# Routing scores of a product-key FFN: queries stationary instead of keys stationary and transposes

**Trace summary.** How to read it: one execution, slowest core, us unless ns; L and a number is a source line. 1 busy time by engine, 2 the same in 40 slices (tenths; PEclk the granted TensorE clock), 3 DMA queues, 4 the chain that set the end, 5 groups by cost and what they waited for, 6 DMA issues and landing times.

```text
span 753.6 us, 11971 instructions
## 1 busy us (share of the span) xinstructions
PE 665.1 (88%) x3728; PEld 538.8 (72%) x3728; DVE 568.4 (75%) x1424; ACT 324.1 (43%) x670; POOL 294.4 (39%) x208
## 2 busy tenths in 40 slices
PE   0678999999859989899898989898798999999996
PEld 0557888888758857566665757565687888888886
DVE  4998896797972848686877779685889895876941
ACT  3454433426215525554645455554453524324232
POOL 5255373443622352323334242323035452732632
PEclk9999999999969979999999999999999999999999
DMA  9102000000000000000000000000000000000000
GB/s 341 48 1 64 1 0 1 0 0 2 0 1 1 1 0 1 1 0 2 1 0 0 0 0 0 0 0 1 0 2 1 2 29 0 0 28 0 28 0 29
DMA packets 6275, 11.05 MB, mean 15 GB/s; under 512 B 736, under 2 KB 5088, under 8 KB 5856
## 3 DMA queue, kind: packets, MB, share of 16 engines
q1 hardware_dynamic: 6240, 10.62, 3.9%
HBM read 8.52 MB, written 2.10 MB: 14 GB/s over the span
## 4 chain that ended last, share of the span: by engine, by line
PE 28%; issue 23%; POOL 11%; DVE 6%; ACT 1%; DVEq 0%; POOLq 0%; ACTq 0%
PE bank L1316 19%; PE bank L1445 6%; POOL workr L1208 3%; POOL adiag L1269 3%; POOL work L1277 2%; PE bank L1322 1%; POOL workr L1212 1%; PE bank L1572 1%; POOL work L1281 1%; POOL work L1220 1%; DVE work L743 1%; PE bank L1569 1%; DVE workr L769 0%; DVE work L526 0%; DVE x L828 0%
## 5 line engine op out<-in xcount | busy, mean ns | idle before, releaser
L1208 POOL TENSOR_TENSOR workr<-work,workr 128x512 fp32r<-128x512 f32 x64 | 90.3, 1412 | 181.2 <-ACT workr L931 181.2
L1445 PEld LDWEIGHTS bank<-wd,workr 128*128 128x128 f32 x768 | 100.7, 193 | 11.1 <-DVE x L609 3.4
L1445 PE MATMUL bank<-wd,workr 128*128 128x256 f32 x768 | 104.4, 286 | 4.0 <-DVE x L609 2.7
L1316 PE MATMUL bank<-workr,wg 128*128 (+1 forms) x384 | 105.7, 411 | 0.9 <-DVE work L571 0.9
L931 ACT ACTIVATE workr<-work 128x512 fp32r<-128x512 f32 x64 | 40.4, 631 | 137.5 <-DVE work L571 118.2
L1316 PE MATMUL bank<-workr,wu 128*128 (+1 forms) x384 | 98.2, 391 | 0.0
L759 DVE SCALAR_TENSOR_TENSOR work<-work,small 128x256 f32<-128x256 f32 x120 | 80.4, 670 | 19.6 <-ACT hist L1088 17.5
L1322 PE MATMUL bank<-cst,work 128*128 128x128 f32 (+1 forms) x400 | 64.3, 285 | 33.9 <-DVE work L453 25.3
L1322 PEld LDWEIGHTS bank<-cst,work 128*128 128x128 f32 (+1 forms) x400 | 47.8, 146 | 63.1 <-issue 45.2
L1316 PE MATMUL bank<-workr 128*128 128x256 f32 (+2 forms) x432 | 77.8, 324 | 11.3 <-DVE workr L769 9.3
L571 DVE SCALAR_TENSOR_TENSOR work<-work,bank 128x512 f32<-128x512 f32 x64 | 43.7, 683 | 54.8 <-PE bank L1316 28.9
(11 more groups left out here) (147 smaller groups left out, 1168.0 us busy)
## 6 DMA issues: line engine op xcount, KB each, us to landing
x<-in_u SPq DMA_DIRECT2D x4, 512.0 KB, 6.9
out<-x SPq DMA_DIRECT2D x4, 512.0 KB, 3.0
work<-in_wu SPq DMA_DIRECT2D x1, 1024.0 KB, 6.0
work<-in_wg SPq DMA_DIRECT2D x1, 1024.0 KB, 8.1
work<-in_wd SPq DMA_DIRECT2D x1, 1024.0 KB, 11.9
work<-in_win SPq DMA_DIRECT2D x1, 640.0 KB, 3.5
work<-in_de SPq DMA_DIRECT2D x1, 512.0 KB, 10.4
work<-in_ue SPq DMA_DIRECT2D x1, 512.0 KB, 11.1
```

The lines of the kernel that those rows point to most:

```text
L1208: gp.tensor_tensor(gus[:, LO, n % 2, :], gu[:, n % 2, :], gus[:, HI, n % 2, :].bitcast(fp32), ALU.subtract)\
L1316: last = nc.tensor.matmul(out, lhsT, rhs, start=n == 0, stop=n == len(pairs) - 1)
L1445: last = nc.tensor.matmul(o, lhsT, rhs, start=u % NU == 0 and m == 0 and g % 2 == 0, stop=u == NU - 1 and m == 2, skip_group_check=True)
```

**Starting point.**

| what | value |
|---|---|
| median of three runs | 754.7 us |
| profiled execution, its own time | 755.52 us |
| its span | 753.6 us |
| TensorE matmul busy | 665.1 us (88%), 3728 instructions |
| TensorE weight load busy | 538.8 us (72%) |
| VectorE busy | 568.4 us (75%) |
| ScalarE busy | 324.1 us (43%) |
| GpSimd busy | 294.4 us (39%) |
| mean granted TensorE clock | 0.966 of full speed |

**Computes.**

```python
queries = (hidden_states @ W_q).reshape(2, n, RETRIEVAL // 2)     # n tokens, 2 x 64
routing = jnp.einsum('tnd,tdk->tnk', queries, keys)               # keys: 2 x 64 x 64
scores2, idx2 = jax.lax.top_k(routing, TOP_K)                     # 8 of 64, on each side
...                                                               # 8 of the 64 pairs, softmax
experts_states = jnp.einsum('nk,nkh->nh', ew, ue)
mlp = jax.nn.silu(x @ gate_w) * (x @ up_w) @ down_w
return mlp.reshape(b, s, h) + experts_states
```

**Modification.** The scores of 128 tokens are one product with the queries of those tokens stationary and the keys moving; its result has the tokens on the partitions already. The first product of 512 columns, the copy of its bank to `rT` and the four transposes go. In the loop ScalarE copies the block's queries to `qblk` ahead of time; the first block of a pass reads `qT` directly, without a copy, and is scored right before the products of unit 1. The early transposes of the mixer no longer wait for the copy out of bank 6.

```diff
             def scores(i, S, part):
                 if part == 0:
-                    act.wait_ge(S["rps"], nth(i + 1))
                     act.wait_ge(S["rtps"], nth(i))
-                    s.activation(rT[:, :], bank[6][:, :], ACT.Copy).then_inc(S["rT"], 1)
+                    s.activation(qblk, qT[:, ds(i * BT, BT)], ACT.Copy).then_inc(S["qblk"], 1)
...
                 step(0, 0, S)
-                scores(0, S, 0)
+                scores(0, S, 1)
                 step(1, 0, S)
-                scores(0, S, 1)
                 step(2, 0, S)
                 scores(0, S, 2)
...
                 pe.wait_ge(S["q"], nth(4))
-                raw_scores(0, S)
+                token_scores(0, S, True)
                 products(1, 0, S, True)
-                token_scores(0, S)
                 products(2, 0, S, True)
...
                 if u == NU + 2:
-                    pe.wait_ge(ffn_s[0]["rT"], nth(BLOCKS))
+                    pe.wait_ge(ffn_s[0]["hl"], nth(BLOCKS * KD))
                     transposed(0, True)
...
-            def raw_scores(i, S):
-                pe.wait_ge(S["rT"], nth(i))
-                mm(bank[6][:, :], [(keys[:, :], qT[:, ds(i * BT, BT)])]).then_inc(S["rps"], 1)
-
-            def token_scores(i, S):
-                pe.wait_ge(S["rT"], nth(i + 1))
+            def token_scores(i, S, first=False):
                 pe.wait_ge(S["rtok"], nth(i))
-                transposes([(cols(bank[7], g), cols(rT, g)) for g in range(GT)]).then_inc(S["rtps"], 1)
+                if first:
+                    q = qT[:, 0:BT]
+                else:
+                    pe.wait_ge(S["qblk"], nth(i))
+                    q = qblk
+                for g in range(GT):
+                    last = mm(cols(bank[7], g), [(cols(q, g), keys[:, :])])
+                last.then_inc(S["rtps"], 1)
...
             def ffn_block(i, S, more, first=None):
-                if more:
-                    raw_scores(i + 1, S)
                 for u in range(START, NU + START * more):
                     products(u, i, S, more)
                     if more and u == START:
                         token_scores(i + 1, S)
```

**Outcome.** Run time stayed within half a per cent, down by 0.37%.

Over 22 runs of each the changed kernel has a median of 753.23 us against 755.33 us, 2.1 us less; the ratio worked out from all runs, which is not the quotient of the medians, is 0.9963 with a 95% interval of 0.9947 to 0.9979, so between 1.6 and 4.0 us are gained, 2.8 us by the middle value. The runs of one kernel scatter by several microseconds (749.66 to 759.08 us with the change), and they scatter with the granted TensorE clock: the fastest had a mean of 0.974, the slowest 0.959. So single profiles can't be compared by their spans.

A forecast was written before the change was run, and what follows sets the result against it. The prediction took TensorE to set the pace inside the FFN passes: 6 x 0.41 = 2.5 us from steady blocks plus 0.3 us from both openings, so 754.7 - 2.8 = 751.9 us, range 750.2 to 753.8.

The forecast's parts named there:

- What bounds the loop: In the FFN passes' loop TensorE sets the pace, its groups without idle time, one F unit every 4.18 us.
- The price of the new scoring: Scoring on TensorE: four fp32 products take 0.89 us a block instead of 1.30 us, leaving 0.41 us.
- Slower by unpipelined records: Scoring on TensorE: eight records take 274 ns each, 2.19 us a block against 1.30, adding 7.1 us; chance of slower 0.06.
- Six blocks: Loop blocks of the FFN passes: six of the eight run steadily and save 0.41 us each, 2.5 us.
- The openings: The two blocks that open a pass: the removed copy wait mostly reappears waiting for VectorE; 0.3 us for both.
- The sum: Whole kernel: the savings in loop blocks and openings come to 2.8 us, from 754.7 to 751.9 us.

**Why the prediction was right.**

The main cause of the measured 2.8 us (0.37%, interval 1.6 to 4.0 us; the medians are 2.1 us apart): in the steady blocks of the FFN passes TensorE works without a pause but for one short wait, and swapping the operands of the scores, so that no transposes are needed, takes 0.41 us off its work in each. A steady block, from one block's residual addition to the next, fell from 49.06 to 48.65 us. With the new scoring in the loop alone it took 48.65 us, with the new scoring in the openings alone 49.06 us.

- **What bounds the loop: right.** The prediction held that TensorE sets the pace there. Four more products of the same kind right behind the scores made the block 0.92 us longer (49.57 us), although the scores were as early as before. The scores made 1.43 us later left it at 48.64 us. So it is TensorE's work and not the time at which VectorE gets the scores. One thing was missed: TensorE's groups do not follow one another without idle time throughout. Once in each block it waits for GpSimd, before and after the change alike, and four products put into that wait cost nothing (48.65 us).
- **The price of the new scoring: right.** It was taken from a like product in the mixer, 0.89 us for eight records, and it is 0.89 us (5.07 us for a unit with scoring, 4.18 us without). The old one cost 1.30 us. The products themselves cost about the same either way, since 4 x 128 columns move instead of 512: four transposes took 0.44 us on the chain of the kernel before, and that is what has gone. The Trainium skill, "FP8 and Floating Point Precision", TensorE Precision Notes, says that true fp32 makes four passes through the array. The traces agree: an unneeded product of 512 fp32 columns, put into a wait at full clock, took 0.885 us (5.31 us for six), and an fp32r product of as many columns in the loop 0.23 us (1.39 us for six), a factor of 3.8.
- **Slower by unpipelined records: did not happen.** The prediction's way to slower was that each of the eight records holds TensorE for its mean of 274 ns. They still have a mean of 275 ns each, but start 0.10 us apart (0.81 us to the next group's start).
- **Six blocks: four.** The prediction counted 0.41 us in six loop blocks, 2.5 us. The first loop block of each pass gave nothing. There VectorE still finishes the routing of the pass's first block, and TensorE waits for it some 10 us into the loop: 0.98 us with the new scoring in the loop, 0.54 us with the old. From the last query product to the block's end it is 40.2 us with either. The prediction took the loop's pace from the last blocks and did not look at the first one. The four others gave 0.40 and 0.32 us in layer 0 (49.94 and 51.53 us before, 49.54 and 51.21 us after) and 0.43 and 0.41 us in layer 1, together 1.56 us.
- **The openings: 0.5 us instead of 0.3.** In layer 1 the opening got 0.46 to 0.49 us shorter, in layer 0 nothing: the wait for the copy did go over into the wait for VectorE, as predicted, 2.32 us in one piece instead of 1.24 and 0.93 us.
- **The sum.** 1.56 + 0.5 = 2.1 us by the traces at equal clock, against 2.8 us predicted, 2.8 us by the measured ratio and 2.1 us by the medians. With six unneeded products in TensorE's wait at the end of the first pass, in both kernels, they were 2.25 us apart by their medians. The rest up to 2.8 us lies inside the measurement's interval. That the forecast total fits better than two of its terms is luck: one was 0.9 us too large, the other 0.2 us too small, and the interval hides the rest.

One part of that rest may be the clock. In the first loop block of layer 1 the kernel before took 40.77 us instead of 40.2 us, because TensorE fell to half clock behind a wait for VectorE and six gate products took 2.76 us instead of 1.54. The second profile of its scoring, with the unneeded products, shows the same (40.79 us); in none of the profiles with the new scoring and an equally short opening did the clock fall there. That would be 0.56 us for the change, but few profiles show it, and no run tested whether it hangs on the change.

What the two profiles show beyond that is the clock and not the change. Their spans differ by 4.8 us; 2.84 us of it fall in the mixer, whose instructions are the same. And the 0.70 us that the change had gained by the third block of layer 0 were gone at the end of the pass: behind a wait of more than 6 us TensorE ran at half its clock, and needed longer for the products there in the changed kernel (7.6 us, 221.9 to 229.4) than before (6.9 us, 222.6 to 229.5). With that wait filled with unneeded products, and the scores moved into TensorE's wait for GpSimd, the kernel took 748.17 us.

**What to carry to other kernels.**

When a result is needed with its other axis on the partitions, swap the operands rather than transpose: with both operands in SBUF the product cost about the same here, and the transposes (0.44 us) and the copy that TensorE waited for went. Count a saving on the engine that sets the pace only in the blocks where it does, and look for a wait behind the place of the change in the first block as well as in the steady one. Work that must stay can be free in a wait of the engine that sets the pace: the same four products cost 0.92 us in one place and nothing in another. And follow such a wait back further than the engine named: the wait for GpSimd begins with a table load of 1.28 us on ScalarE, which in the loop starts only when TensorE's product is there.

**What had not been expected of the hardware.**

Runs of one kernel differed by 1.3%, and their clocks with them: 749.66 us at a mean granted clock of 0.974, 759.08 us at 0.959 (correlation -0.95 over the 22 runs). The stretches at half clock (1.2 instead of 2.4 GHz) stand behind waits of a few microseconds, but not behind each, nor for the same time: behind waits of 2.3 to 3.2 us for VectorE in layer 0's opening, six gate products took 2.93 us in three profiles and 1.65 or 1.66 us in three others. The Trainium skill, "TensorE: Matmul & The Clock Gate", What's actually happening, says that the slow state is the default and that activity releases it. The filled wait agrees: the granted clock behind it was 0.83 with six products and 1.00 in the profile with seven, instead of 0.64. The same section of the Trainium skill says that the window in which activity is watched runs free of the kernel. No run here isolates that; the half-clock stretches of one opening, which lie in different places in different profiles, would fit it. Filling a wait with products that nobody reads gave as much as the change that was studied: with six of them the kernel before went from 755.88 to 752.8 us.
